# Retention groups: keys, queries and gate in new slots with a bank each, with earlier stacking, reordered fills and an earlier second norm

## What was changed

The fills are divided anew: VectorE fills `Kst` and `Qz`, GpSimd `Vh` and the small ones, and those that only the later stages need (`mx`, `Qp`, `Kz`) come last on GpSimd under a semaphore of their own. In retention groups keys are made in slot 0 (bank 6), queries in slot 1 (bank 0), the gate in slot 3 (bank 1). SyncE stacks keys before queries there, and stacks groups 0 and 1 in their own third slot, not in that of the next group. The second norm of retention groups is applied in slot 3 of the group five behind. `act_values(g - 1)`, `dve_values(g - 1)` and `dve_decayed` keep their slots.

```diff
+    bankQ, bankG = bank[:, 0, :], bank[:, 1, :]
...
-    for b in [*Qz, *Kst, *mx, *Vh, *Qp, *Kz]:
...
-        engine = (pool, dve)[settings % 2]
-        engine.memset(flat, 1.0 if b in Vh else 0.0).then_inc(s_set, 1)
+    for b in [*Kst, *Qz]:
+        dve.memset(all_of(b), 0.0).then_inc(s_set, 1)
+        settings += 1
+    for b in Vh:
+        pool.memset(all_of(b), 1.0).then_inc(s_set, 1)
...
+    for b in [*mx, *Qp, *Kz]:
+        pool.memset(all_of(b), 0.0).then_inc(s_zero, 1)
...
     def sp_stack(g):
         sp.wait_ge(*f_T(GT * (g - 2) + GT - 1))
+        if kind(g) == "ret":
+            sp_stack_keys(g)
+            sp_stack_queries(g)
...
-        if k == 2 and begun(g - 1):
-            if g == 1:
+        if k == 2 and g < 2:
+            if g == 0:
                 sp.wait_ge(s_set, settings)
+            sp_stack(g)
+        if k == 2 and begun(g - 1) and g - 1 >= 2:
             sp_stack(g - 1)
...
     def pe_first(g, k):
+        if k == 0 and kind(g) == "ret":
...
+            pe.wait_ge(*f_kl(g - 1))
+            pe.matmul(bankA, w["K"], xT[g % 2][:, :], start=True, stop=True).then_inc(f_K.of(g), 1)
+        if k == 1 and kind(g) == "ret":
             pe.wait_ge(*f_ql(g - 1))
+            pe.matmul(bankQ, w["Q"], xT[g % 2][:, :], start=True, stop=True).then_inc(f_Q.of(g), 1)
+        if k == 3 and kind(g) == "ret":
+            pe.wait_ge(*f_gate(g - 1))
+            pe.matmul(bankG, w["G"], xT[g % 2][:, :], start=True, stop=True).then_inc(f_G.of(g), 1)
...
     def act_first(g, k):
-        if k == 1 and kd == "ret":
+        if k == 3 and ret:
...
-            act.activation(gate[g % 5][:, :], bankA, ACT.Sigmoid, bias=column("a_bg")).then_inc(f_gate.of(g), 1)
-        if k == 2:
+            act.activation(gate[g % 5][:, :], bankG, ACT.Sigmoid, bias=column("a_bg")).then_inc(f_gate.of(g), 1)
+        if k == (0 if ret else 2):
...
-        if k == 3:
+        if k == (1 if ret else 3):
...
-            act.activation(qh[g % 2][:, :], bankA, ACT.Identity,
+            act.activation(qh[g % 2][:, :], bankQ if ret else bankA, ACT.Identity,
...
+        if k == 3 and begun(g - 5) and kind(g - 5) == "ret":
+            act_normalise(1, g - 5, tiles_of(g - 5)).then_inc(f_y.of(g - 5), 1)
-        if k == 0 and begun(g - 6) and not last(g - 6):
+        if k == 0 and begun(g - 6) and kind(g - 6) == "cross":
             act_normalise(1, g - 6, tiles_of(g - 6)).then_inc(f_y.of(g - 6), 1)
...
     def dve_slot(s):
-        if k == 3 and begun(g):
-            dve_low(g, f_qh, ...)
-        if k == 2 and begun(g):
-            dve_low(g, f_kh, ...)
+        if begun(g) and k == (1 if kind(g) == "ret" else 3):
+            dve_low(g, f_qh, ..., bankQ if kind(g) == "ret" else bankA)
+        if begun(g) and k == (0 if kind(g) == "ret" else 2):
+            dve_low(g, f_kh, ..., bankA)
```

More of the change, by code:

```diff
@@ L204, in build @@
     bankA, bankB = bank[:, 6, :], bank[:, 7, :]
+    bankQ, bankG = bank[:, 0, :], bank[:, 1, :]
     x2 = nc.dram_tensor("x2_scratch", (T_N, P), F32).ap()
     h_turned = nc.dram_tensor("h_turned", (NG, P, GT, P), F32).ap()
-    s_w, s_fill, s_set, s_choice = (ctx.enter_context(nc.semaphore(n)) for n in (
-        "s_w", "s_fill", "s_set", "s_choice"))
+    s_w, s_fill, s_set, s_choice, s_zero = (ctx.enter_context(nc.semaphore(n)) for n in (
+        "s_w", "s_fill", "s_set", "s_choice", "s_zero"))
     l_x = count("l_x", 16, NG)
@@ L269, in build, with all_of @@
     settings = 0
-    for b in [*Qz, *Kst, *mx, *Vh, *Qp, *Kz]:
+    def all_of(b):
         letters = " ".join("abc"[:len(b.shape) - 1])
-        flat = b.ap() if len(b.shape) == 2 else b[tuple([slice(None)] * len(b.shape))].rearrange(f"p {letters} -> p ({letters})")
-        engine = (pool, dve)[settings % 2]
-        engine.memset(flat, 1.0 if b in Vh else 0.0).then_inc(s_set, 1)
+        return b[tuple([slice(None)] * len(b.shape))].rearrange(f"p {letters} -> p ({letters})")
+    for b in [*Kst, *Qz]:
[3 more added lines that the diff above has]
+        pool.memset(all_of(b), 1.0).then_inc(s_set, 1)
         settings += 1
@@ L406, in sp_stack, with sp_stack_queries @@
         sp.wait_ge(*f_T(GT * (g - 2) + GT - 1))
+        if kind(g) == "ret":
+            sp_stack_keys(g)
+            sp_stack_queries(g)
+        else:
+            sp_stack_queries(g)
+            sp_stack_keys(g)
+    def sp_stack_queries(g):
         sp.wait_ge(*f_ql(g))
@@ L410, in sp_stack, with sp_stack_keys @@
                 sp.dma_start(Qz[g % 2][2 * term + i:P:8, i, :, :], q[g % 2][i:P:2, :]).then_inc(l_Q.of(g), 16)
+    def sp_stack_keys(g):
         sp.wait_ge(*f_kl(g))
@@ L465, in pe_scores @@
         g, t, m = n // GT, n % GT, n - NG * GT
+        if m == 0:
+            pe.wait_ge(*f_ql(NG - 1))
+            pe.wait_ge(*f_gate(NG - 1))
         if t == 0:
@@ L540, in pe_first @@
         w = weights_of(g)
-        if k == 0 and kind(g) != "ret":
-            pe.wait_ge(*f_ql(g - 1))
+        if k == 0 and kind(g) == "ret":
+            if g == 0:
+                pe.wait_ge(l_first, 16)
+            pe.wait_ge(*l_xT(g))
+            pe.wait_ge(*f_kl(g - 1))
+            pe.matmul(bankA, w["K"], xT[g % 2][:, :], start=True, stop=True).then_inc(f_K.of(g), 1)
+        if k == 1 and kind(g) == "ret":
+            pe.wait_ge(*f_ql(g - 1))
+            pe.matmul(bankQ, w["Q"], xT[g % 2][:, :], start=True, stop=True).then_inc(f_Q.of(g), 1)
+        if k == 3 and kind(g) == "ret":
+            pe.wait_ge(*f_gate(g - 1))
+            pe.matmul(bankG, w["G"], xT[g % 2][:, :], start=True, stop=True).then_inc(f_G.of(g), 1)
+        if kind(g) == "ret":
+            return
+        if k == 0:
+            pe.wait_ge(*(f_kl if kind(g - 1) == "ret" else f_ql)(g - 1))
             pe.wait_ge(*f_y(AT[KINDS[KINDS.index(kind(g)) - 1], own(g)]))
             pe_turn(bankA, tiles_of(g)).then_inc(f_xT.of(softmaxed(g)), 1)
[L545 to L551, removed]
+        if k == 1 and g == NG:
+            pe.wait_ge(l_others, 32)
         if k == 2:
[L553 to L556, removed]
+            pe.wait_ge(*f_xTs(softmaxed(g)))
             if kind(g) == "cross":
@@ L672, in act_first @@
         kd = kind(g)
-        if k == 0 and kd != "ret":
+        ret = kd == "ret"
+        if k == 0 and not ret:
             act.wait_ge(*f_V(g - 2))
@@ L699, in act_score_keys @@
         if g == NG:
-            act.wait_ge(s_set, settings)
+            act.wait_ge(s_zero, 6)
         act.wait_ge(*f_S(GT * (m - 2) + GT - 1))
@@ L844, in dve_maxima @@
         m = n - NG * GT
+        if m == 0:
+            dve.wait_ge(s_zero, 6)
         dve.wait_ge(*f_mT(m // GT - 2))
@@ L850, in dve_maxima, with dve_low @@
                           AX_X, ALU.max, negate=True).then_inc(f_max.of(m), 1)
-    def dve_low(g, ready, slots_free, low, high, bias, done):
+    def dve_low(g, ready, slots_free, low, high, bias, done, source):
         dve.wait_ge(*slots_free)
         dve.wait_ge(*ready(g))
-        dve.scalar_tensor_tensor(out=low[g % 2][:, :], in0=bankA, scalar=column(bias), in1=high[g % 2][:, :],
+        dve.scalar_tensor_tensor(out=low[g % 2][:, :], in0=source, scalar=column(bias), in1=high[g % 2][:, :],
                                  op0=ALU.add, op1=ALU.subtract).then_inc(done.of(g), 1)
@@ L979, in dve_slot @@
             dve_values(g - 1)
-        if k == 3 and begun(g):
-            dve_low(g, f_qh, l_Q(g - 2), ql, qh, {"ret": "a_bq", "cross": "x_bq", "self": "k_zero"}[kind(g)], f_ql)
-        if k == 2 and begun(g):
-            dve_low(g, f_kh, l_K(g - 2), kl, kh, {"ret": "a_bk", "cross": "x_bk", "self": "k_zero"}[kind(g)], f_kl)
+        if begun(g) and k == (1 if kind(g) == "ret" else 3):
+            dve_low(g, f_qh, l_Q(g - 2), ql, qh, {"ret": "a_bq", "cross": "x_bq", "self": "k_zero"}[kind(g)], f_ql,
+                    bankQ if kind(g) == "ret" else bankA)
+        if begun(g) and k == (0 if kind(g) == "ret" else 2):
+            dve_low(g, f_kh, l_K(g - 2), kl, kh, {"ret": "a_bk", "cross": "x_bk", "self": "k_zero"}[kind(g)], f_kl, bankA)
         if NG * GT <= s - LP < TILES and (s - LP) % 2:
```

## The computation

```python
Q = (x @ Wq + bq).reshape(B, S, H, DH).transpose(0, 2, 1, 3)     # H = 16, DH = 8
K = (x @ Wk + bk).reshape(B, S, H, DH).transpose(0, 2, 1, 3)
V = (x @ Wv + bv).reshape(B, S, H, DH).transpose(0, 2, 1, 3)
scores = jnp.einsum('bhsd,bhtd->bhst', Q, K) / math.sqrt(DH)
retained = jnp.einsum('bhst,bhtd->bhsd', scores * mask, V)       # mask: 0.99 ** (i - j) for i >= j
...
normed = (retained - mu) * jax.lax.rsqrt(var + LN_EPS) * gamma + beta
G = jax.nn.sigmoid(x @ Wg + bg)
return normed * G @ Wo + bo
...
x = _layernorm(x + _L0_attn_ref(x, ...), axis=-1)
```

## Baseline

| what | value |
|---|---|
| time, median of 3 (lowest, highest) | 1239.07 us (1224.99, 1242.72) |
| time of the profiled execution; its span | 1233.24 us; 1231.9 us |
| busy over the span: PE, GpSimd (POOL), VectorE (DVE), ScalarE (ACT) | 84%, 74%, 69%, 57% |
| granted TensorE clock over the span | 0.922 |
| fill of a `Qz` (or `Kz`): GpSimd; VectorE | 3512 ns; 1765 ns |
| fill of a `Kst` (or `Qp`): GpSimd; VectorE | 1805 ns; 912 ns |
| 60 to 260 us: ScalarE's `Vh` copy waits for VectorE's V | 37.4 us in 12 waits |
| 60 to 260 us: ScalarE's `qh` waits for the product of the queries | 45.9 us in 12 waits |
| 60 to 260 us: TensorE's scores (L501) wait for VectorE's P | 22.6 us in 24 waits |
| 60 to 260 us: GpSimd's `ve` waits for VectorE's statistics | 16.6 us in 13 waits |

### Its profile

The page is one execution under the profiler, slowest core; times in us unless marked ns, Lnnn a source line. Parts: engine busy times, 40 slices in busy tenths (PEclk is TensorE's granted clock), DMA queues, the critical chain, the costliest instruction groups (busy, mean ns, idle before and its releaser), DMA issues.

```text
span 1231.9 us, 49208 instructions
## 1 busy us (share of the span) xinstructions
PE 1031.4 (84%) x19309; PEld 782.0 (63%) x19309; DVE 850.9 (69%) x2340; ACT 699.4 (57%) x1628; POOL 911.0 (74%) x861
## 2 busy tenths in 40 slices
PE   4878888898999999999998998867777899999552
PEld 2555555555666666666665666667677789999341
DVE  4677777765888888787686889544454466676585
ACT  2455555546666665555455555345555477777376
POOL 5888878876767767788787778856656676677596
PEclk9999899987999999899899999678898899999786
DMA  5465322222333433334333333122222235542463
GB/s 150 129 183 157 104 78 78 71 69 62 106 101 99 116 108 108 98 101 113 108 102 93 84 106 98 49 59 67 66 57 64 76 106 147 143 140 60 143 180 94
DMA packets 153185, 125.47 MB, mean 102 GB/s; under 512 B 22123, under 2 KB 141420, under 8 KB 152924
## 3 DMA queue, kind: packets, MB, share of 16 engines
q1 hardware_dynamic: 131996, 92.36, 27.5%
q0 software_dynamic: 8416, 17.38, 4.2%
q10 hardware_dynamic: 12544, 12.59, 3.4%
HBM read 45.64 MB, written 30.95 MB: 62 GB/s over the span
## 4 chain that ended last, share of the span: by engine, by line
PE 47%; POOL 18%; issue 13%; DVE 8%; ACT 8%; another core or an unknown queue 2%; DMA 1%; ACTq 1%; SPq 1%; POOLq 0%; DVEq 0%
PE bank L1254 10%; PE bank L1245 10%; POOL Plo L798 6%; PE bank L564 4%; PE bank L626 4%; POOL block_rows L815 3%; PE bank L454 2%; DVE P L873 2%; PE bank L561 2%; PE bank L524 2%; PE bank L501 2%; PE bank L461 2%; PE bank L531 2%; PE bank L477 1%
## 5 line engine op out<-in xcount | busy, mean ns | idle before, releaser
L798 POOL TENSOR_TENSOR Plo<-P 128x1024 f16<-128x1024 f32 x192 | 364.1, 1897 | 109.3 <-ACT P L754 83.9
L1298 POOL DMA_INDIRECT expert_rows<-yo,ix x135 | 171.3, 1269 | 99.3 <-DVE ix L1292 59.9
L1269 ACT ACTIVATE G<-bank,we 128x128 f32<-128x128 f32 x540 | 154.5, 370 | 83.2 <-PE bank L1245 47.2
L849 DVE TENSOR_REDUCE mx<-bank 128x16 f16<-128x1024 f32 x128 | 156.7, 1224 | 35.6 <-PE bank L477 33.4
L1254 PE MATMUL bank<-we,G 128*128 128x128 f32 x1080 | 153.6, 288 | 30.7 <-ACT G L1269 22.2
L815 POOL DMA_INDIRECT block_rows<-xs,slots x128 | 131.8, 1030 | 39.8 <-issue 34.1
L1254 PEld LDWEIGHTS bank<-we,G 128*128 128x128 f32 x1080 | 139.1, 201 | 34.4 <-ACT G L1269 23.9
L1245 PE MATMUL bank<-hTb,we 128*128 128x128 f32 x1080 | 149.7, 283 | 4.8 <-issue 2.7
L524 PEld LDWEIGHTS bank<-Vh,P 64*128 64x128 bf16 x3072 | 124.0, 94 | 41.6 <-issue 25.6
L524 PE MATMUL bank<-Vh,P 64*128 64x17 f16 (+1 forms) x3072 | 145.4, 170 | 4.9 <-issue 4.9
L526 PE MATMUL bank<-Vl,P 64*128 64x16 f16 x3072 | 143.4, 167 | 4.1 <-issue 3.8
(11 more groups left out here) (188 smaller groups left out, 2202.5 us busy)
## 6 DMA issues: line engine op xcount, KB each, us to landing
Qz<-qh SPq DMA_DIRECT2D x192, 64.0 KB
Kst<-kh SPq DMA_DIRECT2D x192, 64.0 KB
xrow<-block_rows SPq DMA_DIRECT2D x135, 65.0 KB
y_t<-expert_rows SPq DMA_DIRECT2D x16, 512.0 KB, 4.2
Qz<-ql SPq DMA_DIRECT2D x96, 64.0 KB
Kst<-kl SPq DMA_DIRECT2D x96, 64.0 KB
xT<-xt SPq DMA_DIRECT2D x16, 256.0 KB, 3.0
xs<-x SPq DMA_DIRECT2D x16, 256.0 KB, 3.9
```

The lines of the kernel that those rows point to most:

```text
L798: pool.tensor_tensor(Plo[n % 3][:, :], P32[n % 3][:, :], upper(n), ALU.subtract).then_inc(f_Pl.of(n), 1)
L849: dve.tensor_reduce(columns, bank[:, S_BANK:S_BANK + 2, :].rearrange("p r (j i k) -> p r j i k", i=2, k=S), AX_X, ALU.max, negate=True).th ...
L1269: i = act.activation(G[b][:, c, :], bank[:, 2 + p, c * P:(c + 1) * P], ACT.Gelu_apprx_tanh, bias=we[b][:, B1 + c:B1 + c + 1])
L1298: pool.indirect_dma_start(ydst[:, :], bass.IndirectOffsetOnAxis(ix2[s % DEEP][:, :], 0), yo[s % DEEP][:, :], None).then_inc(b_sc.of(s), 16)
```

## Forecast, written ahead of the run

Retention was taken as bound by a chain of waits through all engines, 16 to 17 us per group. Gains of 7 us (start), 13 (turns) and 2 (overlap) gave 1239 - 22 = 1217 us, range 1198 to 1234, 8 times in 10.

## Measured

The kernel now needs 1.5% more time.

The change makes the kernel slower by 1.5%: 1254.79 us (median of 10 runs, 1246.22 to 1264.38) against 1236.54 us for the kernel before (10 runs), ratio 1.0148 with a 95% interval of 1.0104 to 1.0191. The medians differ by 18 us. The profiled executions, 1233.24 us before and 1260.73 after, lie 27.5 us apart, so what follows from their traces shows somewhat more of the loss than the medians do.

A forecast was written before the change was run, and what follows sets the result against it.

The forecast's parts named there:

- The chain of waits moves from ScalarE to VectorE and is about 1 us shorter per turn: Steady retention turns: norm, gate and keys' product leave slot 0's chain; about 1 us per turn, some 13 turns, 13 us.
- the sum: Whole kernel: 7 us at the start plus 13 us in the turns, 20 us, plus 2 us for overlap.
- The low part of the keys costs its 0.76 us on VectorE: Retention turn: 0.76 us now stands between the low part of V and the next decay, which TensorE's scores await.
- The second norm becomes free in slot 3: Retention: the 1.63 us norm leaves slot 0 for slot 3, where ScalarE waits for V about 3.1 us per group.
- First scores 7 us sooner: Kernel start: VectorE's fills ready near 8 us rather than 13, so first scores, at 28.79 us before, come 7 us earlier.
- 2 us from better overlap at the first groups: First groups: 2 us added to the gain for work that overlaps better.
- A slower kernel by a late decay in slot 1, at 1252 us: Retention turns: keys' low part delays slot 1's decay 1.5 us each, 20 us lost against 7 won, about 1252 us.
- GpSimd's 13.98 us of work in a turn cap the gain at 2 us: Steady retention turns: GpSimd, busy 13.98 us per turn, limits the gain per turn to 2 us.

## Afterwards

### Why the prediction was wrong

The forecast was 1217 us, faster; the kernel takes 1254.79 us, slower by 1.5% (ratio 1.0148, 1.0104 to 1.0191). The main cause is TensorE's clock. The 128x512 products of keys, queries and gate now stand in slots 0, 1 and 3, and slot 2 has none; there or just ahead of it TensorE's clock falls to the 1.2 GHz level, from 60 to 260 us in every turn (the time from one group to the next), and the two products that follow on the chain run at it. The granted clock from 60 to 270 us fell from 0.92 to 0.79. The output product of a group took 2.05 us and the gate's 1.92 to 2.0, against 1.13 and 1.05 at the full clock. Turns grew from 16.55 to 17.63 us, 15 times: 16 us. With one otherwise useless product put into slot 2 the kernel took 1231.71 us, level with the kernel before (ratio 0.9989); with the gate's product moved into slot 2 it took 1221.98 us (0.988); with the slots put back, 1222.32 us (0.9925).

The Trainium skill, in "TensorE: Matmul & The Clock Gate", "HAM oscillation — how this bites in real kernels", tells of a loop in which a wait in every turn throttles TensorE anew each time. This case's trace agrees that the fall comes back turn by turn: from 60 to 270 us the shortest output product after the change took 421 ns, where 275 was the median before. It differs in the waits: the loop there waits some 3 to 5 us for DMAs, while in the turn from 138.57 to 156.25 us TensorE waited for other engines, 1.03, 0.88 and 1.20 us, and was busy for the other 14.5 of 17.7 us.

The same turn at a granted clock of 1.00 separates the order of the work from the clock:

| kernel | turn at the full clock | mean of 15 turns |
|---|---|---|
| before | 15.63 us | 16.55 us |
| after | none from 60 to 270 us | 17.63 us |
| after, a useless product added in slot 2 | 15.69 us | 16.58 us |
| after, the gate in slot 2 | 14.90 us | 15.59 us |
| after, gate, keys and queries in their old slots | 15.04 us | 15.97 us |
| the same, second norm late again too | 15.63 us | 16.41 us |

Step by step:

- *The chain of waits moves from ScalarE to VectorE and is about 1 us shorter per turn.* This is the step that failed. The order of the chain came as said: norm and sigmoid left it, the low part of the keys stands ahead of the decay. But at the full clock the new order takes 15.69 us against 15.63 before, so it gains nothing, and the clock, which the sum had at nothing, then adds 2.0 us (17.7) in most turns, where it added 0.9 on average before (16.55 against 15.63). Two readings led there. The turn of 139 to 156 us, from which the forecast took norm, sigmoid and product of the keys as links, was itself one at a low clock (0.81); in a turn at the full clock the chain ran over the decay, its rounding rest and the gating of `OT`, and norm and sigmoid were not links of it. And all links were priced at the clock of the kernel before.
- *The low part of the keys costs its 0.76 us on VectorE.* About right: 0.65 us per turn, the difference between 15.69 and 15.04 us at the full clock with the new and the old slots. With only the low parts moved one slot later the kernel still took 1247.2 us (ratio 1.0101, 1.0026 to 1.0175), with turns 0.6 us shorter.
- *The second norm becomes free in slot 3.* The direction was right, the size was not: it gives 0.4 to 0.6 us per turn and not its full 1.63. In the kernel before, the gating of `OT` waited for ScalarE's `OT` for only 0.57 us once GpSimd was free; with the norm early that wait is gone, and GpSimd's own work bounds the stretch. With the norm early the gating begins 1.92 us after the end of slot 1's decay, with the norm late 2.55. Put back beside the slots, the norm brought the kernel to 1234.94 us (0.9968) from 1222.32 (0.9925). The 0.6 us that it gives and the 0.65 that the low part costs cancel.
- *First scores 7 us sooner.* Wrong; they came 2.4 us later, first gated `OT` 5.5 us later. VectorE could go on at 8.3 us, but its two additions to `Kst` ran beside GpSimd's long fills and took 6.21 us instead of 1.41. With these fills held back the additions took 1.42 us, and the first scores began at 25.6 us instead of 31.2; the time, 1253.88 us (ratio 1.0174), did not measurably change. Besides, the load of `xT` for the third group, which stood behind the sooner stacks in SyncE's list, held TensorE for 5.11 us until 27.5 us; this was read from the trace and not tried.
- *2 us from better overlap at the first groups.* The forecast gave no row for them, and no run shows such a gain: the first gated `OT` came 5.5 us later.
- *A slower kernel by a late decay in slot 1, at 1252 us.* This was the other side that the forecast named. The time is near by luck, as the reason is a different one: the delay is 0.65 of the 1.5 us named, the second norm wins it back, and the clock was not in it.
- *GpSimd's 13.98 us of work in a turn cap the gain at 2 us.* The cap was never reached; between 100 and 150 us GpSimd's busy time fell to 37.43 us in 50 (42.63 before).

What stays open: why the clock fell in some turns of the kernel before too, which had its product in slot 2; which stretch of TensorE's work brings the fall (in the turn from 138.57 us on it came at 147.6, before the wait for the gated `OT`); and what share of the loss the low clock of the first 50 us has (0.80 against 0.99).

### What to carry to other kernels

A product in a stretch where TensorE otherwise waits can pay for itself through the clock, as here the product of the keys in slot 2. A filler, a product whose result nobody reads, need not be enough where there is one already: both kernels had one in every slot of retention (a pair of 128x256 products), and the clock fell all the same; with a pair of 128x512 added in slot 2 the time was back at 1231.71 us. Before a product is moved to where it looks shorter, the durations of the products behind it on the chain are to be priced at both clock levels, and the move tried with a filler in the old place. If a filler alone brings the time back, real work in its place can do better, here the gate (1221.98 us; the filler 1231.71). Parts of one change are worth timing apart: here the earlier norm and the slots worked against each other and only their sum was seen. And a price in time is best taken from a turn whose granted clock is known: the forecast's came from one at 0.81.

### What the runs showed of the hardware

- TensorE's clock depended on where the work stood and not only on how much there was: with equal work, one product in slot 2 instead of slot 3 changed the granted clock of the whole profiled execution from 0.876 to 0.915 and the time by about 33 us (1254.79 to 1221.98, from runs in different comparisons). An estimated 12 us of these (15 turns of 15.69 against 14.90 us at the full clock) are a shorter chain and not the clock. With the useless product added in slot 2 instead, the chain is as it was, and the clock of 0.910 alone brought 1231.71 us.
- The clock fell to the 1.2 GHz level in a turn in which TensorE's longest wait was 1.20 us and it was busy for 14.5 of 17.7 us.
- Two VectorE additions of a column to float16 buffers of 2048 columns took 6.21 us together beside GpSimd's fills and 1.42 us without them. Nearly all of it was the first, which ended only once the second of two fills of 3.5 us had; VectorE's own fills beside GpSimd's took 0.91 and 1.76 us, as before. The Trainium skill, "SBUF — State Buffer", "Who interferes with whom", has GpSimd and a VectorE operation in a mode with two ports shut each other out for the whole instruction. These two durations agree with it; that the additions ran in such a mode no run shows.
